# One resident place for two b blocks, nine slots for x pieces, and twelve steps for each half of the resident products

### What does this kernel compute?

```python
a = pair_rep @ Wa + ba
b = pair_rep @ Wb + bb
g = jax.nn.sigmoid(pair_rep @ Wg + bg)
update = jnp.einsum('bjic,bjkc->bikc', a, b)
update = g * update
update = update @ Wo + bo
x = pair_rep + update
mu = jnp.mean(x, axis=-1, keepdims=True)
var = jnp.mean(jnp.square(x - mu), axis=-1, keepdims=True)
return (x - mu) * jax.lax.rsqrt(var + LN_EPS) * gamma + beta
```

### What does the change do?

The second of the b blocks that share a place is the last job of a tile (block 7); it is written where block 1 lay, after the first half's products have used that block. So `resident` has 11 places in place of 12, 8 KB less per partition, and the x pieces get two slots more, nine in all. The first half's products run beside 12 steps in place of 16, so the last job of a tile has none beside it. The later buffers of the same memory move down; the loads of ring parts 2, 3 and 4 wait for less than before; of the last half's 16 groups of products 11 come first in the turn in place of 10; and the order of output columns on the host follows the new places.

```diff
-PLACES = AB_BLOCKS
+PLACES = AB_BLOCKS - 1
...
-X_SLOTS = 7
+X_SLOTS = 9
...
-X_PIECE_AT = 32768
+X_PIECE_AT = 24576
...
-RING_AT = [32768, 45056, 57344, 0, 12288]
+RING_AT = [24576, 36864, 49152, 0, 12288]
...
-FIRST_HALF_STEPS = range(8 * JOB_STEPS, 12 * JOB_STEPS)
-B_PLACES = {2: 0, 3: 1, 0: 2, 1: 3, 4: 4, 5: 5, 6: 6, 7: 7}
+FIRST_HALF_STEPS = range(8 * JOB_STEPS, 11 * JOB_STEPS)
+B_PLACES = {2: 0, 3: 1, 0: 2, 1: 3, 7: 4, 4: 5, 5: 6, 6: 7}
...
+def resident_place(is_b, block):
+    if not is_b:
+        return block
+    place = B_PLACES[block]
+    return A_BLOCKS + place - place // B_HALF
...
-    LAST_FIRST = 10
+    LAST_FIRST = 11
     TAIL = QUADS - LAST_FIRST
...
-        b_first = A_BLOCKS + half * B_HALF
+        b_first = A_BLOCKS + half * (B_HALF - 1)
...
             sp.wait_ge(projected, PROJECTED)
-            sp.wait_ge(stored[0], 16 * (len(jobs) // STAGES))
             stored_tiles(sp, 3)
             load_part(2)
-            sp.wait_ge(residents.products, (2 * ROW_TILES - 1) * residents.QUADS + residents.TAIL)
+            last = (2 * ROW_TILES - 1) * residents.QUADS
+            sp.wait_ge(residents.products, last + 3)
             stored_tiles(sp, 4)
-            for part in range(3, RING):
-                load_part(part)
+            load_part(3)
+            sp.wait_ge(residents.products, last + residents.TAIL)
+            load_part(4)
...
-                where = place_of(is_b, ab_block)
+                where = resident_place(is_b, ab_block)
```

More of the change, by code:

```diff
@@ L75 @@
 REST_BYTES = 79872
-X_PIECE_AT = 32768
+X_PIECE_AT = 24576
 STAGE_AT = X_PIECE_AT + X_SLOTS * PIECE * P * 4
 WEIGHTS_AT = 77824
-RING_AT = [32768, 45056, 57344, 0, 12288]
[L81 to L85, removed]
+RING_AT = [24576, 36864, 49152, 0, 12288]
+X_T_AT = [61440, 69632, 49152, 0]
+O_T_AT = [16384, 24576, 32768, 40960]
+GATED_AT = [8192, 10240, 12288]
+STATS_AT = 14336
+GATE_AT = [57344, 59392]
 JOBS = [(4, True, 2), (5, True, 3), (0, True, 0), (0, False, 0), (1, True, 1), (1, False, 1), (2, False, 2), (3, False, 3),
@@ L306, in load_piece @@
                     sp.wait_ge(projected, final_step[piece - X_SLOTS] + 1)
-                sp.dma_start(c.x_piece[:, (piece + 1) % X_SLOTS].rearrange("p i j -> p (i j)"),
-                             x_cols[piece]).then_inc(piece_in[(piece + 1) % X_SLOTS], 16)
+                sp.dma_start(c.x_piece[:, piece % X_SLOTS].rearrange("p i j -> p (i j)"),
+                             x_cols[piece]).then_inc(piece_in[piece % X_SLOTS], 16)
             def store_block(n):
@@ L400, in _ @@
                     piece = first_piece[n] + s
-                    pe.wait_ge(piece_in[(piece + 1) % X_SLOTS], 16 * (piece // X_SLOTS + 1))
+                    pe.wait_ge(piece_in[piece % X_SLOTS], 16 * (piece // X_SLOTS + 1))
                     if step >= PSUM_SLOTS:
@@ L406, in _ @@
                         last = nc.tensor.matmul(c.ps_ab[:, step % PSUM_SLOTS, i, :],
-                                                c.x_piece[:, (piece + 1) % X_SLOTS, i, :],
+                                                c.x_piece[:, piece % X_SLOTS, i, :],
                                                 c.w_ab[:, P:2 * P] if is_b else c.w_ab[:, 0:P],
@@ L801, in row_and_column_runs @@
     rows = [part(both), part(a_only)]
-    columns = [part(b_only[0]), part(both), part(b_only[1]), part(b_only[2])]
+    half = lambda g, n: slice(g * COL_GROUP + n * BLOCK, g * COL_GROUP + (n + 1) * BLOCK)
+    columns = [part(b_only[0]), part(both), half(b_only[2], 1), part(b_only[1]), half(b_only[2], 0)]
     return rows, columns
```

### What does the profiler show before the change?

How to read it: one execution, slowest core, us unless ns; L and a number is a source line. 1 busy time by engine, 2 the same in 40 slices (tenths; PEclk the granted TensorE clock), 3 DMA queues, 4 the chain that set the end, 5 groups by cost and what they waited for, 6 DMA issues and landing times.

```text
span 835.5 us, 14288 instructions; the slowest of 8 cores (819.1 to 835.5 us)
## 1 busy us (share of the span) xinstructions
PE 781.7 (94%) x5760; PEld 741.0 (89%) x5760; DVE 484.1 (58%) x1456; ACT 182.5 (22%) x394; POOL 142.6 (17%) x66
## 2 busy tenths in 40 slices
PE   4998999998999999999999999998869999999993
PEld 4998999998999998999989999888868788888882
DVE  0665676674767755776766641001000688888887
ACT  0000000000000000000000001000011499999996
POOL 0000000000000000000000000000000088888885
PEclk9899999999999999999999999999998999999997
DMA  7999999589999699997899999999997145555423
GB/s 178 310 282 295 320 314 316 184 241 288 317 321 333 204 243 309 313 314 248 237 292 314 290 285 348 340 342 340 339 339 297 51 153 202 200 191 190 178 102 152
DMA packets 84114, 219.56 MB, mean 263 GB/s; under 512 B 4816, under 2 KB 54992, under 8 KB 75984
## 3 DMA queue, kind: packets, MB, share of 16 engines
q1 hardware_dynamic: 82608, 218.12, 80.6%
q10 hardware_dynamic: 1440, 0.53, 0.4%
HBM read 151.52 MB, written 67.11 MB: 262 GB/s over the span
## 4 chain that ended last, share of the span: by engine, by line
PE 56%; DMA 22%; ACT 16%; issue 3%; DVE 2%; ACTq 0%; DVEq 0%
PE banks L406 34%; PE banks L146 13%; DMA ring<-ab_scratch 12%; ACT o_t L554 10%; PE banks L449 6%; DMA x_piece<-in_x_cols 5%; ACT x_t L540 5%; DMA ab_scratch<-stage 3%; DMA bias_ab<-in_L_conv_ba 2%; ACT gate L537 1%; DMA w_ab<-in_L_conv_Wb 1%; PE banks L435 1%; PE banks L489 1%; DVE resident L579 0%; DVE o_t L763 0%
## 5 line engine op out<-in xcount | busy, mean ns | idle before, releaser
L406 PE MATMUL banks<-w_ab,x_piece 128*128 128x128 f32 x3072 | 374.7, 281 | 21.1 <-DMA x_piece<-in_x_cols 6.9
L406 PEld LDWEIGHTS banks<-w_ab,x_piece 128*128 128x128 f32 x3072 | 364.3, 198 | 23.1 <-DMA x_piece<-in_x_cols 10.9
L579 DVE TENSOR_TENSOR resident<-banks,bias_ab 128x512 f32<-128x512 f32 x192 | 132.2, 688 | 172.4 <-DMA ab_scratch<-stage 76.8
L782 POOL TENSOR_TENSOR o_t<-o_t,gamma_b 128x1024 f32<-128x1024 f32 x30 | 71.0, 2365 | 682.0 <-ACT o_t L554 682.0
L449 PE MATMUL banks<-ring 128*128 128x256 f32 x512 | 134.1, 418 | 15.7 <-DMA ring<-ab_scratch 15.7
L449 PEld LDWEIGHTS banks<-ring 128*128 128x128 f32 x512 | 126.1, 335 | 23.7 <-DMA ring<-ab_scratch 21.7
L146 PE MATMUL banks<-resident 128*128 128x128 f32 x1024 | 132.5, 276 | 0.7 <-DVE stage L579 0.5
L146 PEld LDWEIGHTS banks<-resident 128*128 128x128 f32 x1024 | 123.3, 192 | 1.8 <-DVE stage L579 0.7
L525 ACT ACT_TABLE_LOAD x1 | 1.3, 1283 | 512.3 <-PE banks L449 512.3
L554 ACT ACTIVATE o_t<-banks,shift,scale 128x128 f32<-128x128 f32 x256 | 95.5, 459 | 1.3 <-DVE shift L704 1.2
L579 DVE TENSOR_TENSOR stage<-banks,bias_ab 128x512 f32<-128x512 f32 x128 | 86.9, 679 | 0.0
(11 more groups left out here) (28 smaller groups left out, 299.7 us busy)
## 6 DMA issues: line engine op xcount, KB each, us to landing
x_piece<-in_x_cols SPq DMA_DIRECT2D x160, 512.0 KB, 11.2
ab_scratch<-stage SPq DMA_DIRECT2D x48, 1024.0 KB, 11.7
ring<-ab_scratch SPq DMA_DIRECT2D x32, 1536.0 KB, 18.9
x_t<-in_x_tokens SPq DMA_DIRECT2D x16, 1024.0 KB, 5.9
out_dram<-o_t SPq DMA_DIRECT2D x15, 1024.0 KB, 3.9
out_dram<-o_t SPq DMA_DIRECT2D x4, 256.0 KB, 2.3
w_ab<-in_L_conv_Wb ACTq DMA_DIRECT2D x1, 64.0 KB, 5.9
bias_ab<-in_L_conv_bb ACTq DMA_DIRECT2D x1, 64.0 KB, 9.9
```

What stands on the lines that cost most here:

```text
L406: last = nc.tensor.matmul(c.ps_ab[:, step % PSUM_SLOTS, i, :], c.x_piece[:, (piece + 1) % X_SLOTS, i, :], c.w_ab[:, P:2 * P] if is_b else ...
L579: return nc.vector.tensor_tensor(out, products_of, bias, ALU.add)
L782: nc.gpsimd.tensor_tensor(tiles, tiles, by_row(c.gamma_b, rows), ALU.mult).then_inc(scaled, 1)
```

### How long did it take before?

| what | value |
|---|---|
| median of three runs | 838.86 us |
| profiled execution, its own time | 837.41 us |
| its span, slowest core | 835.5 us (cores 819.1 to 835.5) |
| TensorE busy | 781.7 us, 94% |
| VectorE busy | 484.1 us, 58% |
| ScalarE, GpSimd busy | 182.5 us, 142.6 us |
| DMA | 219.56 MB, mean 263 GB/s |

### Did it help?

The edit cost 1.9% of the run time.

After the change the kernel takes 862.91 us (median of six runs) where the kernel before, run beside it, takes 846.23 us. The ratio is 1.0194, with a 95% interval from 1.0139 to 1.0249. The profiled execution of the kernel after took 855.31 us, its slowest core 853.5 us.

The account below looks back on a forecast made before the run. TensorE was taken to set the pace where the change acts, DMA engines close behind, and ring loads to bound the gather stage. 6.6 + 5.1 - 3 + 1 = about 10 us won gave 829 us, between 819 and 840.

Parts of the forecast that it names:

- The step that failed: Projection, first half's products: moving them from 16 steps to 12 leaves TensorE's work as it is, costing only 1 us a tile.
- 1 us a tile for the bare last job: End of each tile: its last job has no resident products beside it; 1 us lost a tile, 3 us in the sum.
- 76.8 us of VectorE's waiting: Projection: VectorE waits 76.8 us for stores in the kernel before, and this was said to hardly reach TensorE.
- The waits for x pieces: Three later tiles: TensorE's stops of 2.55, 2.18 and 1.89 us should go, two more slots loading 1 MB more ahead.
- the prize: Three later tiles: 6.6 us won when TensorE's three stops for x pieces go.
- the clock's 5.1 us: Three later tiles, stretches of 19 us with granted clock down to 0.91: most of that loss, 5.1 us, should go.
- The rival: Three tile changes: stores become the limit, TensorE loses some 8 us in each, about 852 us; 0.05 for over 2% slower.
- The gather stage: From 512 to 652 us, bound by the ring's loads at 324 GB/s: keeps its length, starts earlier by what was won.
- the 1 us that was counted for the earlier ring loads: Loads of ring parts 2 to 4, asked for earlier: worth perhaps 1 us.

### Why was the prediction wrong?

The prediction was about 10 us faster, 829 us between 819 and 840; measured was a ratio of 1.0194 (1.0139 to 1.0249), 862.91 us against 846.23 us.

**The main cause.** Running the first half's products (those of the first four b places, beside the last steps of a tile) beside 12 steps in place of 16 costs the time by itself: the kernel before with that one line changed took 848.18 us against 828.73 us, ratio 1.0225 (1.0157 to 1.0293), and the whole change on the same chip 850.07 us, ratio 1.0233. It works through stores. A job may write its stage only when the store of two jobs before has landed, and behind the jobs of a tile that have no resident products beside them VectorE waits about 5 us for that. There the first half begins. With 4 units (one channel's product each) beside a step TensorE had 5.5 us of work before it needed a sum that VectorE owed, and stopped for 1.24 us; in the kernel before with only the first job's steps made as dense as in the change, 5.33 units, it had 3.7 us and stopped for 3.17 us, at the same wait of VectorE (5.03 and 5.17 us). That the store carries it is shown by a third stage, put in the room of the two slots with the twelve steps kept: VectorE's waits for stores and TensorE's waits for sums went to zero, and the kernel took 825.17 us against 833.04 us, ratio 0.9928 (0.9886 to 0.9971). Without that stage, with the two slots taken out and all else of the change kept, TensorE still waited 9.6 us a core for sums.

**The step that failed.** The prediction said that moving the products to 12 steps "leaves TensorE's work as it is" and charged 1 us a tile for the bare last job. The amount of work is indeed the same, but its order was the slack that hid VectorE's waits. The prediction read that 76.8 us of VectorE's waiting "hardly reach TensorE" and took this as a property of the stores; it was one of the 4 units a step, and of the core that it read. That core, the slowest, had no wait for sums; the eight cores of the same trace had 3.8 us of them in the mean. On core 3, for one, TensorE waited like this from 20 to 482 us (`u_all` stands for a sum; us in total, times, longest):

```profile
PE banks L146 <- DVE u_all L161: 4.2, 3, 2.2
PE banks L406 <- DVE stage L589: 2.7, 2, 1.8
PE banks L146 <- DVE u_all L159: 1.9, 1, 1.9
```

On one chip TensorE's waits for sums rose from 2.5 us a core to 10.9, those for PSUM slots that VectorE had not emptied from 6.8 to 10.5, and the clock loss (TensorE's busy time times the share of the clock that was not granted) from 3.2 to 7.6 us; the projection ended at 485.6 us where it had ended at 469.7. Of the 10.2 us by which TensorE's idle time grew, 8.4 lie in the first job of the first half. The 1 us a tile for the bare last job was mis-sized as well: TensorE stops for 0.2 us in all at the three tile changes, and for 1.4 us in place of 0.6 at the end of the last tile.

**The waits for x pieces** went, as forecast: 1.4 us a core before, none after, on one chip. But the prize was sized by one core, the slowest of its run, which had 6.3 us where the eight cores had 3.0 in the mean, and the prediction let the clock's 5.1 us come back with it. In the same stretch the stores are late too, so with the x pieces there TensorE stops for VectorE in the same place: in the job ahead of the first half its stops only shrank from 4.7 to 4.0 us a core, and the clock loss grew. Putting the other parts of the change on top of the twelve steps moved the ratio from 1.0225 to 1.0233: the slots won nothing that can be measured.

**The rival** that the prediction named, stores that become the limit and so about 852 us, had the right carrier, stores that land late, but the wrong place and the wrong reason. It expected x traffic ahead of the stores and a stop at the change of tiles, behind the bare last job. The store that the stop waits for, that of a tile's seventh job, landed in 12.9 us before and 13.4 after (medians of all cores and tiles on one chip), and the stops lie inside the tile, where the first half begins. That its 852 us, 1.6% above the kernel before, come near the measured 1.9% is luck. The chance of 0.05 was for slower by over 2%, which 852 us would not be.

**The gather stage** nearly kept its length and moved: from its first to its last matmul 157.5 us before and 159.0 us after on one chip, means of the cores. The gap between the projection and the first part shrank from 7.5 to 6.5 us, the 1 us that was counted for the earlier ring loads. So the loss lies in the projection, which ended 15.9 us later.

**What stays open.** Starting the first job densely, with 16 steps kept, costs 1.0102 (1.001 to 1.0195); undoing only that in the kernel after leaves 1.0111 (1.0012 to 1.0209). So the dense start is about half of the loss by these middle values, and the intervals are wide. The other half was not told apart by a run. In the traces it is not in stops at the eight other steps, which are denser too, nor at the tile changes: with the twelve steps alone TensorE stops in the same two jobs as with the dense start alone, for 16.3 us together against 13.9, and 0.9 us more at the end of the projection. Whether a third stage would win more with the old 16 steps was not run either.

The Trainium skill, in "Perfetto Trace Analysis", section "Optimization Strategy", says that a gap which repeats on the engine that should be full can mean too few buffers for the next tile. The runs agree, and show that one has to ask which buffer: two more x slots, with the small parts of the change that go with them, moved the ratio from 1.0225 to 1.0233; a third stage of the same 8 KB in their place gave 0.9928.

### What carries over to other kernels?

A wait on an engine off the path is harmless only as long as the engine on the path has other work to do meanwhile; before work is moved, ask at each such wait how many microseconds of work stand between it and the first result that is owed. Concentrating the same work into fewer steps takes that slack away though no engine does more. When room for a buffer becomes free, give it to the one whose late return ends a stop, seen in the chain behind the stop, and size the gain from all cores rather than from the slowest core of one run.

### What was unexpected of the hardware?

Issuing the stores from ScalarE's queue, with the x loads left on SyncE's, made the changed kernel take 904.49 us against 833.04 us of the kernel before, 8.6% more, where the change alone costs about 2%. Over 450 us of the projection the DMA moved 246 GB/s, against 283 GB/s in the kernel before; the median store landed in 8.6 us, yet the longest wait of VectorE for a store was 14.1 us, against 7.2 with the change and 6.5 before (slowest cores). The Trainium skill, in "Perfetto Trace Analysis", section "DMA Optimizations", says it may make sense to give loads to one issuing engine and stores to another; this run went the other way. Why single stores landed so late was not found.

After a stop of 3.41 us a step of 16 matmuls took 3.34 us where the one before it took 1.95 us, and the granted clock from 212.5 to 216 us was 0.55, near the 1.2 GHz level: a stop of TensorE can cost more than its own length. It need not: with the dense start alone a stop of 3.17 us was followed by a step of 1.95 us, at a granted clock of 1.00, the 2.4 GHz level.

VectorE's total wait for stores fell, from 68.2 to 48.8 us a core, while the kernel became slower. The fall lies in the last three jobs of a tile, from 25.5 to 0.5 us; in the other nine the waits grew, from 42.7 to 48.2 us. The dense start alone does the same to the last three (1.1 us), without a bare last job. Whether the stop ahead of them or their own denser steps give those stores the time was not tested.
